# Attention lead-in: the first stage's slots placed first, in half pieces, with fewer warm-up matmuls

**Trace summary.** One profiled execution on the slowest core, in us unless ns is written; L12 is line 12 of the kernel. 1 busy time (PEld: TensorE's weight loads), 2 busy tenths in 40 slices (PEclk: granted clock), 3 DMA queues, 4 the chain that ended last, 5 costly groups with the idle time before them and its releaser, 6 DMA issues.

```text
span 120.9 us, 2425 instructions; the slowest of 8 cores (119.5 to 120.9 us)
## 1 busy us (share of the span) xinstructions
PE 113.2 (94%) x870; PEld 38.9 (32%) x870; DVE 93.8 (78%) x115; ACT 88.2 (73%) x185; POOL 42.0 (35%) x117
## 2 busy tenths in 40 slices
PE   6999899999999999998999999899999989999940
PEld 2254535523222232222322223322322232332530
DVE  6328953999999999998999999899899890350350
ACT  4032553353899999998899999889999888883451
POOL 1081799989620933310302112031030221006030
PEclk9999999999999999999999999999999999999997
DMA  3860144833865665942006006003200000000202
GB/s 89 216 234 0 43 98 109 220 57 116 157 168 148 213 179 119 238 110 76 7 5 170 14 5 167 14 5 104 75 5 11 3 5 5 1 5 0 87 0 87
DMA packets 10156, 10.18 MB, mean 84 GB/s; under 512 B 2300, under 2 KB 7712, under 8 KB 10144
## 3 DMA queue, kind: packets, MB, share of 16 engines
q1 hardware_dynamic: 9552, 9.46, 29.9%
q0 software_dynamic: 256, 0.26, 0.9%
q10 hardware_dynamic: 336, 0.30, 0.8%
HBM read 4.25 MB, written 4.72 MB: 74 GB/s over the span
## 4 chain that ended last, share of the span: by engine, by line
PE 83%; ACT 8%; DVE 5%; issue 1%; POOLq 1%; POOL 0%
PE banks L526 21%; PE banks L486 16%; PE banks L506 10%; PE banks L560 6%; PE banks L536 6%; ACT probs L750 5%; PE banks L603 4%; PE banks L619 4%; PE banks L614 3%; DVE neg_max L882 3%; PE banks L599 2%; PE banks L543 2%; PE banks L607 2%; PE banks L640 2%; PE banks L551 1%; PE banks L634 1%
## 5 line engine op out<-in xcount | busy, mean ns | idle before, releaser
L882 DVE TENSOR_REDUCE neg_max<-banks 128x2 f32<-128x1024 f32 x64 | 74.5, 1220 | 2.4 <-PE banks L506 2.2
L750 ACT ACTIVATE probs<-banks 128x512 f32<-128x512 f32 x128 | 68.4, 597 | 6.1 <-PE banks L486 4.1
L486 PE MATMUL banks<-qk_slot 64*128 64x512 bf16 x128 | 38.3, 382 | 1.3 <-ACT probs L750 1.3
L506 PE MATMUL banks<-qk_slot 64*128 64x512 bf16 x128 | 35.6, 382 | 0.3 <-DVE neg_max L882 0.2
L526 PE MATMUL banks<-probs,v_slot 128*32 128x256 f32 x400 | 31.3, 390 | 0.0
L1021 POOL CAST max_parts<-neg_max 128x8 bf16<-128x8 f32 x16 | 3.0, 189 | 48.6 <-DVE neg_max L882 48.5
L486 PEld LDWEIGHTS banks<-qk_slot 64*128 64x128 bf16 x128 | 8.7, 93 | 26.9 <-ACT probs L750 18.1
L526 PEld LDWEIGHTS banks<-probs,v_slot 128*32 128x32 f32 x400 | 8.2, 108 | 17.1 <-issue 9.7
L506 PEld LDWEIGHTS banks<-qk_slot 64*128 64x128 bf16 x128 | 6.8, 93 | 4.1 <-DVE neg_max L882 3.1
L536 PE MATMUL banks<-probs,v_slot 128*32 128x512 f32 x56 | 7.0, 601 | 0.0
L603 PE MATMUL banks<-warm 128*128 128x512 bf16 x13 | 5.5, 594 | 0.9 <-POOL warm L962 0.9
(11 more groups left out here) (95 smaller groups left out, 107.6 us busy)
## 6 DMA issues: line engine op xcount, KB each, us to landing
qk_slot<-qk_scr SPq DMA_DIRECT2D x12, 256.0 KB, 3.8
qk_scr<-parts SPq DMA_DIRECT2D x4, 384.0 KB, 4.4
qk_scr<-qk_slot SPq DMA_DIRECT2D x4, 256.0 KB, 4.2
qk_scr<-parts SPq DMA_DIRECT2D x4, 256.0 KB, 4.2
x_all<-x_t SPq DMA_DIRECT2D x2, 256.0 KB, 4.1
qk_scr<-parts SPq DMA_DIRECT2D x4, 128.0 KB, 3.9
qk_slot<-parts SPq DMA_DIRECT2D x15, 32.0 KB, 1.9
qk_slot<-parts POOLq DMA_DIRECT2D x8, 32.0 KB, 1.9
```

The costliest lines, as they stand in the source:

```text
L486: pe.matmul(bank, qk_slot[rows, m, 1, u, P * c:P * c + P], qk_slot[rows, m, 0, u, :], start=True, stop=True).then_inc(t_full, 1)
L506: mm = pe.matmul(pair[:, h, :], qk_slot[rows, m, 0, u, P * c:P * c + P], qk_slot[rows, m, 1, u, :], start=True, stop=True)
L750: act.activation(probs[:, m % 2, c, u, h, :], next(shifted_banks), ACT.Exp, scale=SCALE).then_inc(p_ready, 1)
L882: dve.tensor_reduce(neg_max[:, n % 3, :, c], score_pair(step), AX.X, ALU.max, negate=True).then_inc(s_read, 1)
```

**Starting point.**

| | us |
|---|---|
| median of 3 runs | 124.31 (122.62 to 124.33) |
| the profiled execution | 122.74 |
| its span, slowest core | 120.9 |
| spans of the eight cores | 119.5 to 120.9 |

**Task.**

```python
# x: (16, 512, 128) f32; 16 heads of 8
xq = rope(x @ wq.T); xk = rope(x @ wk.T); xv = x @ wv.T
scores = einsum('bqhd,bkhd->bhqk', xq, xk) / sqrt(8)
out = einsum('bhqk,bkhd->bqhd', softmax(scores), xv).reshape(B, S, 128)
x = layernorm(x + out @ wo.T)
x = layernorm(x + x @ sign(ffn_weight).T)
```

**Modification.** All of it acts ahead of step 5. Ten warm-ups run before the table matmuls, and no light ones or further warm-ups stand between them and q; three light matmuls stand between q and k. SyncE loads wk, third after input and table; ScalarE loaded it before. GpSimd's subtractions for q work on half pieces. Stage 0's slots are placed before stage 1's on every queue, with ScalarE's one placement given to SyncE and one high copy of k to GpSimd. The values of batch 1 move from before the first scores to steps -5 and -4, and their copy from VectorE to ScalarE. The work for the second batch and the layers of the input is spread in half pieces over steps -9 to -1, where no fillers remain. GpSimd's clears of `v_slot` and `z` move to its start.

```diff
@@ -47,13 +47,13 @@
-WARM, LIGHT_WARM, WARM_MORE, PAUSE = 11, 2, 2, 3
+WARM, PAUSE = 10, 3
 LIGHT = P // 4
...
 HIGH, MIDDLE, LOW = 0, 1, 2
-PLACED_BY_SP, PLACED_BY_ACT, PLACED_BY_POOL = 6, 1, 5
+PLACED_BY_SP, PLACED_BY_POOL = 6, 6
 PLACED_STAGES, SECOND_BY_SP, SECOND_BY_POOL = 2, 9, 3
@@ -128,13 +128,17 @@
 ROUNDS = W_ROUNDS + INPUT_ROUNDS
-ROUNDS_AT = [-8, -7, -3]
-LATE_RAWS_AT = [-6, -5]
...
-FILLERS_AT = {-4: 1, -1: 1, 0: 2, 1: 2, 2: 2, 3: 2, 4: 2, 5: 2}
...
-ROPE_AT = [-9, -4]
...
+INPUT_AT = {-9: [(0, 0)], -8: [(0, 1), (1, 0)], -7: [(1, 1)], -4: [(2, 0)], -3: [(2, 1)]}
+RAWS_AT = {-6: [(2, 0)], -5: [(2, 1)], -2: [(3, 0)], -1: [(3, 1)]}
+VALUES_AT = {-5: 0, -4: 1}
+READS_AT = {-8: [0], -7: [1], -3: [2]}
+RAW_READS_AT = {-5: 2, -1: 3}
+VALUES_READ_AT = -4
...
+FILLERS_AT = {0: 2, 1: 2, 2: 2, 3: 2, 4: 2, 5: 2}
...
+TURNS_AT = {-9: [(0, 0), (0, 1), (0, 2)], -2: [(1, 0)], 0: [(1, 1)], 4: [(1, 2)]}
 REST_AT = [-1, 7]
...
@@ -374,11 +377,11 @@
-        def place(queue, m, side, part, done):
...
-            queue.wait_ge(part_ready[0][side][part], 1 if part == LOW and side == Q_SIDE else PIECES[0])
+        def place(queue, m, side, part, done, which=slice(None)):
...
+            queue.wait_ge(part_ready[0][side][part], PIECES[0])
             rows = slice(GH * HD * m, GH * HD * (m + 1))
-            for term in terms_of(side, part):
+            for term in terms_of(side, part)[which]:
                 queue.dma_start(qk_slot[term:P:ROW_KINDS, m, side, :, :], parts[rows, 0, side, part, :]).then_inc(done, 16)
...
@@ -412,6 +415,7 @@
             sp.dma_start(table_rows[:, :], table.bitcast(bf16)).then_inc(table_in, 16)
+            sp.dma_start(wk[:, :, :], wk_t).then_inc(w_in[1], 16)
             sp.dma_start(ident[:, :], ident_in).then_inc(ident_done, 16)
@@ -422,9 +426,10 @@
             place(sp, 0, Q_SIDE, HIGH, gather_done[0])
+            place(sp, 0, K_SIDE, HIGH, gather_done[0], slice(0, 2))
+            place(sp, 0, K_SIDE, LOW, gather_done[0])
             sp.wait_ge(fills, 6)
             place(sp, 1, Q_SIDE, HIGH, gather_done[1])
-            place(sp, 0, K_SIDE, HIGH, gather_done[0])
             place(sp, 1, K_SIDE, HIGH, gather_done[1])
...
@@ -493,11 +500,10 @@
                 elif step:
-                    pe.wait_ge(v_read, BATCH)
+                    pe.wait_ge(v_read[0], 1)
                 if u == 0 and c == 0:
...
                         pe.wait_ge(placed_by_pool, PLACED_BY_POOL * 16)
-                        pe.wait_ge(placed_by_act, PLACED_BY_ACT * 16)
                     if m == 1:
...
@@ -602,17 +609,25 @@
-            def values(b):
-                for t in range(TILES):
+            def values(b, tiles=range(TILES)):
+                for t in tiles:
                     mm = pe.matmul(values_banks[b][:, P * t:P * t + P], x_all[:, b, P * t:P * t + P], wv[:, :], start=True, stop=True)
-                mm.then_inc(v_full, 1)
+                if t == TILES - 1:
+                    mm.then_inc(v_full[b], 1)
...
                 side, swapped = divmod(n, 2)
-                if n >= 2:
-                    pe.wait_ge(w_read, W_ROUNDS + n - 1)
                 pe.matmul(banks[:, raw_banks[n], :], (wq, wk)[side][:, swapped, :], x_all[:, 1, :], start=True, stop=True) \
                     .then_inc(raw_full, 1)
...
+            def half_raw_projection(n, half):
+                side, swapped = divmod(n, 2)
+                if half == 0:
+                    pe.wait_ge(w_read, W_ROUNDS + n - 1)
+                mm = pe.matmul(banks[:, raw_banks[n], halves[half]], (wq, wk)[side][:, swapped, :], x_all[:, 1, halves[half]],
+                               start=True, stop=True)
+                if half == 1:
+                    mm.then_inc(raw_full, 1)
@@ -621,19 +636,17 @@
             warm_up(WARM)
-            light(LIGHT_WARM, 7)
             pe.wait_ge(table_in, 16)
...
                           start=True, stop=True).then_inc(table_full, 1)
-            warm_up(WARM_MORE)
             pe.wait_ge(x_in[0], 16)
...
                               start=True, stop=True).then_inc(qk_full, 1)
-            light(PAUSE - 1, 7)
+            light(PAUSE, 7)
             pe.wait_ge(w_in[K_SIDE], 16)
@@ -642,18 +655,15 @@
             join_weights(0)
-            join_weights(1)
             light(PAUSE, 0)
...
             values(0)
+            join_weights(1)
             light(PAUSE, 0)
             raw_projection(0)
-            light(PAUSE, 0)
+            light(PAUSE - 2, 0)
             join_weights(2)
             raw_projection(1)
-            pe.wait_ge(qk_read, 4 * PIECES[0])
-            values(1)
-            light(2, 0)
@@ -677,17 +687,18 @@
                     weighted_values(m, c, half)
-                if at in LATE_RAWS_AT:
-                    raw_projection(2 + LATE_RAWS_AT.index(at))
-                if at in ROUNDS_AT:
-                    layers_of_input(ROUNDS_AT.index(at))
+                for n, i in INPUT_AT.get(at, []):
+                    layers_of_input(n, i)
+                for n, half in RAWS_AT.get(at, []):
+                    half_raw_projection(n, half)
+                if at in VALUES_AT:
+                    if VALUES_AT[at] == 0:
+                        pe.wait_ge(raw_read, 2)
+                    values(1, range(2 * VALUES_AT[at], 2 * VALUES_AT[at] + 2))
                 if at in FILLERS_AT:
-                    if at < 0:
-                        pe.wait_ge(raw_read, 2)
-                        fill_in(FILLERS_AT[at], banks[:, RING + 1, :])
-                    else:
-                        pe.wait_ge(w_read, W_ROUNDS + sum(when < at for when in ROUNDS_AT))
-                        fill_in(FILLERS_AT[at], o_ps[:, :])
+                    if at == min(FILLERS_AT):
+                        pe.wait_ge(raw_read, 4)
+                    fill_in(FILLERS_AT[at], o_ps[:, :])
@@ -750,7 +761,6 @@
             act.dma_start(wq[:, :, :], wq_t).then_inc(w_in[0], 16)
-            act.dma_start(wk[:, :, :], wk_t).then_inc(w_in[1], 16)
@@ -781,14 +791,12 @@
             high(0, Q_SIDE)
+            middle(0, Q_SIDE)
             round_read(0)
-            middle(0, Q_SIDE)
             high(0, K_SIDE)
...
             raw_copy(0)
-            act.wait_ge(fills, 4)
-            place(act, 0, K_SIDE, LOW, placed_by_act)
             round_read(2)
@@ -805,10 +813,13 @@
                         .then_inc(maxima_read, 1)
-                if at in ROUNDS_AT:
-                    round_read(W_ROUNDS + ROUNDS_AT.index(at))
-                if at in LATE_RAWS_AT:
-                    raw_copy(2 + LATE_RAWS_AT.index(at))
+                for n in READS_AT.get(at, []):
+                    round_read(W_ROUNDS + n)
+                if at in RAW_READS_AT:
+                    raw_copy(RAW_READS_AT[at])
+                if at == VALUES_READ_AT:
+                    act.wait_ge(v_full[1], 1)
+                    act.copy(v_nat[:, 1, :, :], values_banks[1].rearrange("p (t d) -> p t d", d=D)).then_inc(v_read[1], 1)
                 if at in HIGH_AT:
@@ -898,9 +909,8 @@
             low(K_SIDE)
-            for b in range(BATCH):
-                dve.wait_ge(v_full, b + 1)
-                dve.tensor_copy(v_nat[:, b, :, :], values_banks[b].rearrange("p (t d) -> p t d", d=D)).then_inc(v_read, 1)
+            dve.wait_ge(v_full[0], 1)
+            dve.tensor_copy(v_nat[:, 0, :, :], values_banks[0].rearrange("p (t d) -> p t d", d=D)).then_inc(v_read[0], 1)
@@ -962,6 +972,13 @@
             pool.memset(max_parts[:, :, :, :], 0.0).then_inc(setup_g, 1)
+            pool.memset(v_slot[:, :, :, :, :], 0.0).then_inc(setup_g, 1)
+            pool.memset(z[:, :, 2 * D:2 * D + 1], EPS * D ** 0.5).then_inc(setup_g, 1)
+            pool.memset(z_late[:, :, 2 * D:2 * D + 1], EPS * D ** 0.5).then_inc(setup_g, 1)
+            pool.wait_ge(setup_g, 3)
+            for n in range(V_SLOTS):
+                at = 16 * (n % 2) + HD
+                pool.memset(v_slot[:, n, :, :, at:at + 1], 1.0).then_inc(setup_g, 1)
             pool.wait_ge(ident_done, 16)
@@ -974,22 +991,24 @@
             def minus_high(b, side):
-                pool.wait_ge(part_ready[b][side][HIGH], PIECES[b])
-                if b:
-                    pool.wait_ge(part_ready[0][side][LOW], PIECES[0] if side == K_SIDE else 1)
-                pool.tensor_tensor(rope_rest[:, side, :], rope_r[:, b, side, :], parts[:, b, side, HIGH, :], ALU.subtract) \
-                    .then_inc(rest_ready[b][side], PIECES[b])
+                for n in range(PIECES[b]):
+                    pool.wait_ge(part_ready[b][side][HIGH], n + 1)
+                    if b:
+                        pool.wait_ge(part_ready[0][side][LOW], PIECES[0])
+                    pool.tensor_tensor(rope_rest[:, side, piece(b, n)], rope_r[:, b, side, piece(b, n)],
+                                       parts[:, b, side, HIGH, piece(b, n)], ALU.subtract).then_inc(rest_ready[b][side], 1)
...
             def low(b, side):
```

(98 more changed lines are left out.)

**Forecast.** The lead-in to 64 near-gapless VectorE reductions was taken to bound the kernel, through TensorE's order of work and the slots' landing. Both gave 3 us earlier, less 0.3 for stalls: 124.3 - 2.7 = 121.6 us, range 120.3 to 123.3.

**Outcome.** New time over old: 0.9866, so faster.

| | before | after |
|---|---|---|
| median of all runs, us | 124.32 (122.62 to 124.34, 4 runs) | 121.27 (120.3 to 122.23, 4 runs) |
| the profiled execution, us | 122.74 | 121.24 |
| its span, slowest core | 120.9 | 119.5 |
| ratio | | 0.9866, 95% interval 0.9828 to 0.9903 |

The kernel is 1.3% faster, clear of its uncertainty and within 2%. The medians differ by 3.05 us and the ratio stands for only 1.6 us, because it leaves out the slower executions: of the kernel before the three at 124.3, of the kernel after the one at 122.23.

A forecast was written before the change was run, and what follows sets the result against it.

The forecast's parts named there:

- likelier class: Whole kernel: faster by over 2%, chance 0.54, against 0.42 for within 2% and 0.04 for slower.
- Sum of the lead-in: Ahead of the first reduction: TensorE's chain and the slots' landing both say 3 us earlier.
- TensorE alone reaches the first scores near 17.1: TensorE's own work before the first scores: shortened ahead of q and after k's projection, it would end near 17.1 us.
- the forecast's own terms, 1.9 less 0.3 and 0.25: Up to k's projection: 1.9 us of warm-ups and lights gone, table matmuls 0.3 slower, third light matmul 0.25; about 1.1 earlier.
- The slots: Placements before the first scores: GpSimd's six issues end near 15.2 us, 1.9 us to landing gives 16.5 to 17.1.
- the way to the other side: Lead-in: TensorE idles, clock rises later, projections about 2 us longer, first maxima row delayed; 124.8 us, slower at 0.04.
- The stream moves as a whole: 64 VectorE reductions run almost without a gap, 74.5 us busy, so the end moves with the first reduction.
- The 2.7 us: Whole kernel: 3 us earlier, 0.3 us taken off for small stalls; 124.3 - 2.7 = 121.6 us.
- 0.85 us: VectorE's subtractions for k before the first scores: 1.69 us beside GpSimd's, an estimated 0.85 alone.

**Why the prediction was right in its time and wrong in its likelier class.**

**The outcome and its main cause.** The kernel became 1.3% faster (ratio 0.9866), within 2%, where faster by over 2% had been called a little likelier (0.54 against 0.42). The time, 121.27 us, lies by the forecast of 121.6. The change starts the stream of reductions about 3 us earlier, as summed, but only on cores whose clock has risen when q begins. The slowest core is the one where it hasn't: there q takes 3.71 us instead of 1.92, the first reduction comes at 19.04 us instead of 16.85 to 17.39, and the span is 119.5 us where the core before set 120.9. That is 1.4 us in place of 3. A second cause stands right behind it: on four cores the stream itself grew by 1.0 to 1.8 us, and the longest of these, in time with its clock, had a span of 119.0. So without the late core the profiled span would have been only 0.5 us shorter. Where neither occurred, the 3 us are there: three cores of the changed kernel had spans of 117.3 to 118.0, and with the spreads of the first batch's k left out seven of eight had 117.2 to 118.1, at least 2.8 us below 120.9.

**Sum of the lead-in: right in size.** First reductions near 17.1 plus the usual gap were forecast; seven cores show 16.85 to 17.39, on average 2.95 us ahead of before. With the old warm-ups put back in the changed kernel, q to first reduction took 10.8 to 11.0 us against 13.05 before: 2.2 us come from the work behind q (the second batch's values and light matmuls moved away, halves on GpSimd, ScalarE's late placement gone; their shares were not measured apart). Fewer warm-ups start q another 0.7 to 2.1 us earlier (1.6 on average on the in-time cores), of which 0.5 to 1.2 are given back behind q, for the larger part as a wait for slots.

**"TensorE alone reaches the first scores near 17.1": mis-sized.** On core 3 its own work ended near 16.2 us. The table matmuls had been put at the low clock; there they took 0.60 us for two, against 1.03 on the late core, and k's projection ended at 10.30 us instead of 12.00, 1.7 us earlier where 1.1 had been forecast (the forecast's own terms, 1.9 less 0.3 and 0.25, make 1.35). The slots had been put at 16.5 to 17.1 us, and this held: a placement by GpSimd, under way from 14.81 us, landed at 16.66. The two bounds had been taken as equal; the slots bind, and TensorE waits 0.4 to 0.5 us for them on five cores and 1.2 on two, against 0 to 0.3 with the old warm-ups put back. What holds the slots is a path that the forecast didn't have: GpSimd's set-up for the layers' weights, which ends at 8.8 to 9.5 us with either set of warm-ups. It takes up q's high part about 0.6 us late on the five cores and 1.15 on the two (cores 2 and 6), where q starts first, at 5.21 us, and the first reduction comes last of the seven, at 17.37 and 17.39. Moving this set-up was not tried. SyncE's order counts for little at the first reduction: with stage 1's three copies put back in between, it moved by 0.3 us, since SyncE waits 1.3 us for k's high part there anyway.

**The late clock: priced as the way to the other side, left out of the likeliest case.** It had been named as the strongest way to a slower kernel, at 124.8 us; the size of its main term, about 2 us for projections at half speed, was right (q took 1.8 us more), but the late core's first reduction came only 1.9 us behind the others' average, and the profiled execution took 121.24 us. The reason given for it, TensorE idle for its first data, was not: the late core's chain has no gap from 0.93 to 10.06 us, while core 3, in time, stood idle for 0.5 us ahead of the table matmuls. And it was in the ordinary run: one core of eight in the profile of the change, two of eight with SyncE's order put back, one of eight with half of k's spreads issued early, none with k's spreads left out, and five of eight when the new warm-ups alone were put into the kernel before. That last run shows the price in one program: 21.43 to 21.63 us against 19.02 to 19.62 to the first reduction, and no gain in time (ratio 1.0036). The slowest of eight cores decides, so a chance per core becomes the rule for the kernel. With fourteen full warm-ups no profiled core was late, but the last of them began q at 7.55 us and the ratio, 0.9883, can't be told from 0.9866. The Trainium skill, page "TensorE: Matmul & The Clock Gate", section "What's actually happening", says that the number of cold matmuls at the start of one and the same kernel varies from run to run. The traces agree, from core to core of one execution: ten equal warm-ups took 3.70 to 4.45 us, 4.45 where none was fast.

**"The stream moves as a whole": wrong by up to 1.8 us.** From first to last reduction it took 76.9 to 77.2 us before and 78.1 to 78.7 on four cores after. There a 16 KB maxima row, which lands in 1.8 to 1.9 us at the median, took 3.1 to 3.8, issued behind the spreads of q or k (768 KB each); TensorE waited 0.9 to 1.1 us for it. In the kernel before none of the first four rows of any core took over 3.0 us and TensorE waited at most 0.2. The rows moved with the stream and q's spreads did not: on core 3 SyncE issued the first row 2.9 us earlier and q's spreads 0.4 us. Without k's spreads seven cores were back at 77.2 to 77.4 and the eighth, 78.1, had a first row of 3.06 us behind q's. With half of k's spreads issued earlier the first row took 3.75 to 4.46 us on six cores and the stream 78.95 to 80.6; on the two longest of these the granted clock also fell to 0.50 for about 3 us behind the wait. The Trainium skill, page "DMA: Bandwidth & Descriptors", section "Queues, rings and completion order", says that each DMA engine consumes the descriptors of one queue in ring order, though a later one may finish its write before an earlier one; rows and spreads share SyncE's queue here, which fits, but the row was not tried on another queue. In the profile this loss stood 0.5 us behind the late core. With the spreads gone the profiled execution took 120.43 us and the median stayed at 121.27; which core set the other three isn't shown.

**The base.** The 2.7 us were taken from a median of 124.3, while the profile that the sum was read from took 122.74. From there the forecast would have been 120.0, and the profiled run gave 121.24. The good agreement of the time thus owes something to the base. What the 124.3 is stays open, and it bears on the ratio. In nine of 25 further executions of the kernel before, all of 124.3 to 124.4 us, one or two cores had spans of 122.5 to 122.6 and no other core over 121.1. With the old warm-ups put back in the changed kernel, which share TensorE's order of work up to q, a late core finished q at 11.32 us. Against 9.58 on the slowest cores of the kernel before this is an estimated 1.7 us, and 1.6 to 1.7 us is what those long cores lie above 120.9. So the kernel before probably has late cores too, which no kept trace shows. If it has, the ratio sets it without one against the changed kernel with one, and the medians of all executions, 3.05 us apart, compare like with like.

**Left open.** What decides on a given core whether the clock rises by 7 us or only near 10. Restoring all warm-ups didn't exclude it: one core of that kernel still ran half of q slowly (q over at 11.3 us, span 120.7). One profile of each kernel is too few to say how much oftener it is late with fewer warm-ups.

**What to carry to other kernels.**

Sum a lead-in per core, not on the one core that was profiled: where the clock's rise varies from core to core, the metric goes by the latest, and a start that is earlier on seven cores is worth only what the eighth leaves of it. When a chain is shortened, ask what stands next to it: here GpSimd's set-up, off the path before, held the first slots. When a producer is moved ahead, look at what small, urgent transfer now meets the bulk ones on its queue; 16 KB behind 768 KB made TensorE wait about 1 us. A cost that lies behind a slower core shows in spans, not in the time: compare core by core. And see what kind of execution a base is taken from: here two kinds, at 122.6 and 124.3 us, lay 1.7 us apart, more than the ratio's gain.

**What was not expected of the hardware.**

- The clock's rise falls into two groups. On most cores it comes between about 4 and 7 us, and where q began at the low clock it stayed away until about 10 us or a little later, although TensorE is busy all the time: q's eight matmuls then end at 10.06 and 10.07 us in two different kernels.
- Fewer matmuls ahead can thus mean a later start: in the kernel before, ten warm-ups instead of fifteen matmuls ahead of q moved five cores' first reductions from 19.35 to 20.48 us to 21.43 to 21.63.
- VectorE's subtractions for two halves of k took 1.69 us beside a subtraction of GpSimd's and 0.98 us after them, 0.7 us less. The forecast had estimated 0.85 us.
